# Both bias rows of a transformer layer added to the residual by accumulating DMAs instead of by GpSimd

### Which function is being tuned?

```
hidden = x
normed = layernorm(hidden, g1, b1)
q, k, v = (normed @ W + b for W, b in ((Wq, bq), (Wk, bk), (Wv, bv)))
logits = q k^T / sqrt(Hd) + (2 adj - 1)
weights = softmax(logits) * (0.25 + 0.75 adj)
weights = weights / max(weights.sum(-1), 1e-6)
hidden = hidden + (weights @ v) @ Wo + bo
h2 = layernorm(hidden, g2, b2)
ff = gelu(h2 @ Wf1 + bf1) @ Wf2 + bf2
return hidden + ff
```

### Which lines change?

`add_bias` issues a DMA from GpSimd's queue that reads the bias row (broadcast over the 4 graphs) and accumulates it onto 512 KB of `hid` in SBUF. A DMA counts its semaphore up by 16, so every wait on `bias_added` has a count of 16 for each addition. GpSimd waits for the previous transfer of the same row before it issues the next, and VectorE now waits for the transfer before each `residual(u, 0)` and `finish(u, 0)`. The order of the work on all engines stays.

```diff
             def add_bias(k, u):
                 h = hid[:, bass.ds(u * U, U), :]
                 row = (bo_row, bf2_row)[k]
-                pool.tensor_tensor(h, h, row[:, :].unsqueeze(1).to_broadcast([P, U, D]), ALU.add)\
-                    .then_inc(bias_added[k], 1)
+                pool.dma_start(h, row[:, :].unsqueeze(1).to_broadcast([P, U, D]), accum_op=ALU.add)\
+                    .then_inc(bias_added[k], 16)
...
                 inv_std(0, 2)
+                pool.wait_ge(bias_added[0], 16)
                 add_bias(0, 1)
...
                 norm_lo(0, i - 3, 0)
+                pool.wait_ge(bias_added[1], i * 16 - 96)
                 add_bias(1, i - 6)
...
                 h_lo_part(i - 6, 3)
+                pool.wait_ge(bias_added[0], i * 16 - 48)
                 add_bias(0, i - 3)
...
                 h_lo_part(15, 7)
+                pool.wait_ge(bias_added[1], 240)
                 add_bias(1, 15)
...
                 dve.wait_ge(proj_done, i * 2 - 11)
+                dve.wait_ge(bias_added[0], i * 16 - 80)
                 residual(i - 6, 0, flex[0])
...
                 dve.wait_ge(ff2_done, i * 2 - 13)
+                dve.wait_ge(bias_added[1], i * 16 - 96)
                 finish(i - 7, 0, flex[1])
...
                 dve.wait_ge(ff2_done, 31)
-                dve.wait_ge(bias_added[1], 16)
+                dve.wait_ge(bias_added[1], 256)
                 finish(15, 0, flex[1])
```

More of the change, by code:

```diff
@@ L611, in opening @@
                 val_lo_part(1, 1)
+                pool.wait_ge(bias_added[0], 32)
                 add_bias(0, 2)
@@ L615, in opening @@
                 pool.wait_ge(normed[0], 8)
+                pool.wait_ge(bias_added[0], 48)
                 add_bias(0, 3)
@@ L651, in opening @@
                 inv_std(0, 5)
+                pool.wait_ge(bias_added[0], 64)
                 add_bias(0, 4)
@@ L666, in opening @@
                 h_lo_part(1, 2)
+                pool.wait_ge(bias_added[1], 16)
                 add_bias(1, 1)
@@ L691, in opening @@
                 norm_lo(0, 5, 0)
+                pool.wait_ge(bias_added[1], 32)
                 add_bias(1, 2)
@@ L701, in opening @@
                 h_lo_part(2, 2)
+                pool.wait_ge(bias_added[0], 80)
                 add_bias(0, 5)
@@ L726, in opening @@
                 norm_lo(0, 6, 0)
+                pool.wait_ge(bias_added[1], 48)
                 add_bias(1, 3)
@@ L738, in opening @@
                 h_lo_part(3, 3)
+                pool.wait_ge(bias_added[0], 96)
                 add_bias(0, 6)
@@ L814, in closing @@
                 h_lo_part(10, 3)
+                pool.wait_ge(bias_added[1], 160)
                 add_bias(1, 10)
@@ L833, in closing @@
                 p_lo_part(12, 2)
+                pool.wait_ge(bias_added[1], 176)
                 add_bias(1, 11)
+                pool.wait_ge(bias_added[0], 208)
                 add_bias(0, 13)
@@ L864, in closing @@
                 p_lo_part(13, 0)
+                pool.wait_ge(bias_added[0], 224)
                 add_bias(0, 14)
@@ L878, in closing @@
                 p_lo_part(13, 3)
+                pool.wait_ge(bias_added[1], 192)
                 add_bias(1, 12)
@@ L898, in closing @@
                 inv_std(1, 13)
+                pool.wait_ge(bias_added[0], 240)
                 add_bias(0, 15)
                 pool.wait_ge(normed[1], 28)
+                pool.wait_ge(bias_added[1], 208)
                 add_bias(1, 13)
@@ L958, in closing @@
                 inv_std(1, 15)
+                pool.wait_ge(bias_added[1], 224)
                 add_bias(1, 14)
@@ L3172, in opening @@
                 dve.wait_ge(proj_done, 1)
+                dve.wait_ge(bias_added[0], 16)
                 residual(0, 0, flex[1])
@@ L3247, in opening @@
                 dve.wait_ge(proj_done, 3)
+                dve.wait_ge(bias_added[0], 32)
                 residual(1, 0, flex[2])
@@ L3276, in opening @@
                 dve.wait_ge(ff2_done, 1)
+                dve.wait_ge(bias_added[1], 16)
                 finish(0, 0, flex[2])
@@ L3326, in opening @@
                 dve.wait_ge(proj_done, 5)
+                dve.wait_ge(bias_added[0], 48)
                 residual(2, 0, flex[0])
@@ L3344, in opening @@
                 dve.wait_ge(ff2_done, 3)
+                dve.wait_ge(bias_added[1], 32)
                 finish(1, 0, flex[0])
@@ L3402, in opening @@
                 dve.wait_ge(proj_done, 7)
+                dve.wait_ge(bias_added[0], 64)
                 residual(3, 0, flex[0])
@@ L3420, in opening @@
                 dve.wait_ge(ff2_done, 5)
+                dve.wait_ge(bias_added[1], 48)
                 finish(2, 0, flex[1])
@@ L3567, in closing @@
                 dve.wait_ge(proj_done, 21)
+                dve.wait_ge(bias_added[0], 176)
                 residual(10, 0, flex[2])
@@ L3583, in closing @@
                 dve.wait_ge(ff2_done, 19)
+                dve.wait_ge(bias_added[1], 160)
                 finish(9, 0, flex[2])
@@ L3649, in closing @@
                 dve.wait_ge(proj_done, 23)
+                dve.wait_ge(bias_added[0], 192)
                 residual(11, 0, flex[2])
@@ L3665, in closing @@
                 dve.wait_ge(ff2_done, 21)
+                dve.wait_ge(bias_added[1], 176)
                 finish(10, 0, flex[2])
@@ L3724, in closing @@
                 dve.wait_ge(proj_done, 25)
+                dve.wait_ge(bias_added[0], 208)
                 residual(12, 0, flex[2])
@@ L3740, in closing @@
                 dve.wait_ge(ff2_done, 23)
+                dve.wait_ge(bias_added[1], 192)
                 finish(11, 0, flex[1])
@@ L3795, in closing @@
                 dve.wait_ge(proj_done, 27)
+                dve.wait_ge(bias_added[0], 224)
                 residual(13, 0, flex[1])
@@ L3817, in closing @@
                 attended(14, 0)
+                dve.wait_ge(bias_added[1], 208)
                 finish(12, 0, flex[0])
@@ L3869, in closing @@
                 maximum(15, 1)
+                dve.wait_ge(bias_added[0], 240)
                 residual(14, 0, flex[0])
@@ L3901, in closing @@
                 weighted(15, 3)
+                dve.wait_ge(bias_added[1], 224)
                 finish(13, 0, flex[2])
@@ L3926, in closing @@
                 dve.wait_ge(proj_done, 31)
+                dve.wait_ge(bias_added[0], 256)
                 residual(15, 0, flex[2])
@@ L3940, in closing @@
                 dve.wait_ge(ff2_done, 29)
-                dve.wait_ge(bias_added[1], 15)
+                dve.wait_ge(bias_added[1], 240)
                 finish(14, 0, flex[2])
```

### Where does the old version spend its time?

The page is one execution under the profiler, slowest core; times in us unless marked ns, Lnnn a source line. Parts: engine busy times, 40 slices in busy tenths (PEclk is TensorE's granted clock), DMA queues, the critical chain, the costliest instruction groups (busy, mean ns, idle before and its releaser), DMA issues.

```text
span 675.0 us, 19876 instructions
## 1 busy us (share of the span) xinstructions
PE 632.2 (94%) x8212; PEld 441.7 (65%) x8212; DVE 505.3 (75%) x877; ACT 531.3 (79%) x841; POOL 515.3 (76%) x425
## 2 busy tenths in 40 slices
PE   3687698999999999999999999999999999999997
PEld 3365356776676857676676857676685667658665
DVE  3698998778788978887888978777678777867310
ACT  3568679889888888989888888978778987779661
POOL 1546597887979698888889798885888868685843
PEclk9978999999999999999999999999999999999999
DMA  7634215142452232324332232424222423431330
GB/s 195 188 79 66 62 36 124 32 96 41 102 110 64 65 78 73 75 70 97 74 84 60 74 77 65 84 72 80 49 44 53 64 40 88 65 49 33 79 79 31
DMA packets 133563, 50.55 MB, mean 75 GB/s; under 512 B 106240, under 2 KB 133248, under 8 KB 133504
## 3 DMA queue, kind: packets, MB, share of 16 engines
q1 hardware_dynamic: 132416, 48.66, 33.0%
q10 hardware_dynamic: 1088, 1.05, 0.5%
HBM read 16.13 MB, written 8.39 MB: 36 GB/s over the span
## 4 chain that ended last, share of the span: by engine, by line
PE 42%; POOL 25%; issue 13%; DMA 6%; DVE 6%; ACT 4%; SPq 3%; POOLq 0%; DVEq 0%; ACTq 0%
PE flex L2027 23%; PE flex L2140 13%; POOL h_lo L572 7%; POOL p_lo L560 6%; DMA nT_lo<-n_lo 3%; POOL hid L550 3%; PE mixed L2027 2%; POOL v_lo L555 2%; POOL rstd L541 2%; DMA nT_hi<-n_hi 1%; SPq L183 1%; POOL a_lo L568 1%; PE logit L2100 1%; DVE e L3023 1%; POOL var_eps L539 1%
## 5 line engine op out<-in xcount | busy, mean ns | idle before, releaser
L560 POOL TENSOR_TENSOR p_lo<-p,p_hi 128x1024 f16<-128x1024 f32 x64 | 142.2, 2224 | 69.5 <-ACT p_hi L1034 69.5
L572 POOL TENSOR_TENSOR h_lo<-h,h_hi 128x512 f16<-128x512 f32 x128 | 148.0, 1177 | 34.0 <-ACT h_hi L1044 32.7
L2140 PE MATMUL flex<-wf_hi,h_hi 128*128 128x256 f16 x512 | 139.7, 273 | 2.2 <-POOL h_lo L572 1.4
L2140 PE MATMUL flex<-wf_hi,h_lo 128*128 128x256 f16 x512 | 139.5, 273 | 0.0
L2140 PE MATMUL flex<-wf_lo,h_hi 128*128 128x256 f16 x512 | 139.5, 273 | 0.0
L1040 ACT ACTIVATE h<-flex,bias_folded 128x512 f32<-128x512 f32 x128 | 87.7, 686 | 33.3 <-PE flex L2027 24.7
L2027 PE MATMUL flex<-nT_hi,wf_hi 128*128 128x512 f16 x256 | 97.3, 380 | 4.3 <-DMA nT_lo<-n_lo 1.8
L2027 PE MATMUL flex<-nT_hi,wf_lo 128*128 128x512 f16 x256 | 97.0, 379 | 0.0
L2027 PE MATMUL flex<-nT_lo,wf_hi 128*128 128x512 f16 x256 | 97.0, 379 | 0.0
L3028 DVE TENSOR_TENSOR p<-e,weight 128x1024 f32<-128x1024 f32 x64 | 84.3, 1330 | 6.6 <-ACT e L1031 6.6
L3023 DVE TENSOR_TENSOR e<-logit,adjT 128x1024 f32<-128x1024 f32 x64 | 76.5, 1211 | 5.4 <-PE logit L2100 5.4
(11 more groups left out here) (119 smaller groups left out, 1598.3 us busy)
## 6 DMA issues: line engine op xcount, KB each, us to landing
hid<-in_x SPq DMA_DIRECT2D x16, 512.0 KB, 4.0
out<-hid SPq DMA_DIRECT2D x32, 256.0 KB, 2.4
adj_sb<-in_adj SPq DMA_DIRECT2D x16, 256.0 KB, 3.1
h_hi<-in_L_gnn_Wf SPq DMA_DIRECT2D x1, 1024.0 KB, 5.7
h_lo<-in_L_gnn_Wf SPq DMA_DIRECT2D x1, 1024.0 KB, 8.1
nT_hi<-n_hi SPq DMA_TRANSPOSE x32, 3.2
nT_lo<-n_lo SPq DMA_TRANSPOSE x32, 3.1
aT_hi<-a_hi SPq DMA_TRANSPOSE x32, 2.4
```

What stands on the lines that cost most here:

```text
L560: pool.tensor_tensor(p_lo[s][:, :], p32[s][:, :], p_hi[s][:, :], ALU.subtract).then_inc(p_lo_ready, 1)
L572: pool.tensor_tensor(h_lo[:, f, :], h32[:, f % 4, :], h_hi[:, f, :], ALU.subtract).then_inc(h_lo_pool, 1)
L2140: mm = pe.matmul(dst[:, jj * D:(jj + 1) * D], lhs, rhs, start=(f == 0 and n == 0), stop=(f == FC - 1 and n == 2))
```

### How fast was the old version?

| | |
|---|---|
| median of 3 runs | 679.63 us (677.62 to 680.4) |
| profiled execution, its own time | 676.8 us |
| span of the profile | 675.0 us |
| granted TensorE clock, mean | 0.987 of full speed |
| TensorE busy (matmul) | 632.2 us, 94% |
| VectorE busy | 505.3 us, 75% |
| ScalarE busy | 531.3 us, 79% |
| GpSimd busy | 515.3 us, 76% |
| DMA queue of SyncE: packets, MB, share of 16 engines | 132416, 48.66, 33.0% |
| load of `x`, 512 KB: issue to landing, median | 4.0 us |
| transpose of `n_lo` and `n_hi`: issue to landing, median | 3.1 and 3.2 us |
| PE's longest waits, all before 105 us: on the load of adj; on qT; on the transpose of n_lo | 10.5, 5.2 and 4.9 us |
| POOL's idle time after its first two bias additions, until v_hi | 6.68 us |

### What was predicted before the run?

The prediction took TensorE to bound the kernel where the change acts. It summed -0.5 us around opening and closing, 0 in the loop and +1 to +2 us for transposes sharing the DMA engines: 680.5 us, range 676 to 693.

### Faster or slower?

The edit cost 3.0% of the run time.

The changed kernel took 699.04 us (median of 4 runs, 695.88 to 700.66), the kernel before 678.62 us beside it. The ratio is 1.030, with a 95% interval of 1.0256 to 1.0343: slower by 3%, or some 20 us, and above the range of the prediction. The profiled execution took 698.21 us, with a span of 696.4 us.

The account below looks back on a forecast made before the run.

Parts of the forecast that it names:

- the price of sharing the DMA engines: Whole kernel: transposes, landing in 3.1 us, now share DMA engines already a third busy; +1 to +2 us.
- strongest unfavourable case: Issue or contention delays each of 16 units about 0.6 us through a late transpose or h_lo; adds 10 us, giving 690.
- one equal push per unit: Each of 16 units pushed back by about 0.6 us, which adds 10 us.
- 4.0 us to landing: At the end, a load of the same 512 KB landed in 4.0 us; landing within 9 us costs nothing.
- GpSimd isn't waited for in the opening: In the opening, TensorE's waits end on adjacency, transposes and qT, not on GpSimd.
- -0.5 us for a freer GpSimd: Around opening and closing, a freer GpSimd saves 0.5 us.
- freed GpSimd time is worth nothing: In the loop, TensorE has no idle time, so shorter GpSimd work gains 0 us.
- The new wait of GpSimd between its first two transfers: In the opening, GpSimd's 6.68 us idle after the first two bias additions should hide this wait.
- the wait of VectorE at the end: At the end, the last reader starts only at 671.67 us, so a transfer landing within 9 us costs nothing.

### Why was the prediction wrong?

The prediction was 680.5 us, no clear change, with a range of 676 to 693 us; the kernel took 699.04 us, against 678.62 us.

**The main cause: the transfers' traffic holds up the DMA transposes that TensorE waits for.** The changed kernel accumulates 32 times 512 KB onto the residual. With just that traffic, onto parts of the residual that nobody reads, and with none of VectorE's waits for it, the kernel took 698.3 us; with neither additions nor transfers it took 674.08 us. So the traffic, with its issue on GpSimd, costs 24 us. With as many issues but a quarter of the bytes the kernel took 683.22 us, so most of it goes with the bytes. Nor is it the time that the issues hold GpSimd: at 1.3 to 1.4 us each they hold it for less time, at the same places, than the additions of 2.4 to 2.6 us did. In the changed kernel TensorE waited 14.2 us for transposes of `n_lo` and 10.3 us for those of `a_lo` (2.1 us of them belong to the next paragraph), against 8.0 and 4.1 us before, and the slowest transpose of `n_lo` took 7.6 us to land, against 5.2 us. The Trainium skill says in "DMA: Bandwidth & Descriptors", section "SWDGE vs HWDGE vs iDMA", that the DMAs which GpSimd issues and those which SyncE issues stand in different queues of the same DMA engines, and that each engine takes these queues in turn. The transpose that landed in 7.6 us beside two transfers agrees.

**A smaller cause, about 4 us: one instruction of VectorE behind an issue.** In the closing, 3.4 us behind the start of a transfer's issue, VectorE's subtraction for `a_lo` took 4.08 us, where it took 0.69 us before and 0.75 us without additions. Its transpose was issued late and then landed in 2.5 us; TensorE waited 2.1 us, and its granted clock was 0.83 from 583 to 593 us. Around this place the lag behind the kernel before grew from 17.3 to 21.2 us. The subtraction was nearly as slow with copies (3.60 us) and with a quarter of the bytes (3.68 us), so it isn't the amount of traffic that sets this; what does is not shown.

**The failed step: the price of sharing the DMA engines.** The prediction named this mechanism and gave it 1 to 2 us, and 10 us in its strongest unfavourable case. Against a kernel without additions the transfers cost 24 us. Against the kernel before, the profiled execution fell 21.4 us behind; with the 3.9 us around the slow subtraction taken off, some 17 us are left for late transposes and the lower clock behind them. The 10 us were made of one equal push per unit. In fact the loop lost only 3.8 us (8.2 to 12.0 us behind), and the rest fell where it was not looked for: about 8 us before the loop, and 9.4 us in the closing, 5.2 of them around one place where two transfers were issued within 1 us, next to a transpose, and 3.9 at the slow subtraction. Not every late transpose had a bias transfer beside it: one before the loop, issued at 85.86 us, took 4.7 us to land, although the last bias transfer had landed at 83.88 us; a load of `x` was in flight.

**The time of a transfer was taken from a plain load.** The prediction used 4.0 us to landing. The accumulating transfers took 5.9 to 6.5 us. As plain copies of the same bytes, they landed in 3.7 to 3.8 us, their share of the DMA engines fell from 16.9% to 7.6%, the loop ran at its old period of 38.12 us, and the kernel took 689.7 us. So accumulating in place of copying is worth 9 of the 20 us. At the start of the loop the copies were 7.2 us behind and the accumulating transfers 8.2 us, while with a quarter of the bytes the kernel was 0.9 us ahead of the one before: there the loss goes with the bytes, accumulated or not.

**TensorE's clock was left out.** The mean granted clock of the span fell from 0.987 to 0.973. The granted clock has two levels, 2.4 and 1.2 GHz, so the lower one was granted for 2 x 0.013 x 675 = 18 us before and 2 x 0.027 x 696 = 38 us after. At 525 to 535 us, behind the late transpose, it was 0.66, where it had been 1.00. The same matmuls kept TensorE busy 8.2 us longer. So a late transpose was paid for twice: in the wait, and in the matmuls that followed it at the lower clock.

**"GpSimd isn't waited for in the opening" was wrong, in the other direction.** It was read from the list of TensorE's own waits, which up to 105 us has only 0.9 us on GpSimd, and that list ends at the last link. The chain of waits had GpSimd in it from 85.9 to 96.7 us, a bias addition of 2.32 us among its work. Without additions the kernel took 674.08 us, a ratio of 0.9949. So the prediction's -0.5 us for a freer GpSimd was too small: leaving the additions out is worth about 3 us. The changed kernel gained none of it on balance; it was 3.9 us behind at the end of the same stretch.

**What held.** In the loop, freed GpSimd time is worth nothing: without additions one iteration still took 38.12 us. The new wait of GpSimd between its first two transfers (6.48 us) and the wait of VectorE at the end (18.51 us of idle time) cost next to nothing: without VectorE's waits and without that one of GpSimd, the kernel took the same time.

**What stays open.** Nine transfers issued later brought nothing: 699.7 us. The late transpose at the closing's pair landed in 3.0 us again, but the next one then took 5.2 us, and the loop's period grew to 39.00 us. So the collision can be moved, but it was not shown that an order exists in which the transfers are free. Why VectorE's subtraction behind an issue took 3.4 us longer is open. Nor was it split how much of the slow transfers is the small packets and how much the addition itself. With a quarter of the bytes the kernel is still 9 us above the one without additions. In its profiled execution, the fastest of ten and 5.6 us longer, 2.3 us of this lie around the slow subtraction; the rest wasn't taken apart.

### What carries over to other kernels?

Moving work from a half-idle engine to the DMA engines is a trade against whatever else uses them. Ask which transfers the limiting engine waits for, how much later they land if the new ones are in flight, whether an instruction of another engine right behind the issue gets slower, and whether the pause also lowers the clock; look at the opening and the closing as well as the loop. Here they held 17.6 of the 21.4 us. An engine that doesn't stand in the limiting engine's own list of waits can still be on the chain, one or two links back.

### What did the runs show of the hardware?

- An accumulating transfer of 512 KB within SBUF takes more than twice as much of the DMA engines as a copy of the same bytes: 16.9% against 7.6% of 16 engines' time for 32 of them, in 16896 packets (1 KB each) against 4608 (about 4 KB each). It lands in 5.9 to 6.5 us against 3.7 to 3.8 us; accumulating 128 KB lands in 2.8 to 3.0 us. The Trainium skill, in "DMA: Bandwidth & Descriptors", section "Anatomy of one DMA — SWDGE (gpsimd) path", gives a fit of 2.0 us plus the bytes at 436 GB/s. By it, 512 KB would take 3.2 us, an estimate near the copies and far under the accumulating ones, where the measurement decides.
- Issuing one from GpSimd isn't free: 1.3 to 1.4 us of GpSimd's time for the accumulating 512 KB, 0.79 us for the copy of 512 KB, 0.90 to 0.96 us for the accumulating 128 KB. A GpSimd addition of the same 128 x 1024 elements took 2.4 us.
- A DMA issue on SyncE can be stretched too: one transpose in the loop, issued 2 us behind a bias transfer, held SyncE's queue for 2.80 us, where it took 1.21 us before. The DMA engines were 97% busy from 301 to 304 us, while it was issued.
- A VectorE instruction behind a transfer's issue can be stretched: a subtraction of 128 x 512 elements took 4.08 us in place of 0.69 us, 3.4 us behind the start of the issue, and 3.68 us behind one of 128 KB. A multiplication of 128 x 1024 elements before the loop took 4.97 us in place of 1.47 us, 1.8 us behind the start of an issue. What sets this is not shown.
